# Last LayerNorm stage: inverse roots by VectorE's reciprocal and ScalarE's square root, a sixth batch by adding store, the last batch normalised by VectorE

### What is the reference?

```python
x = x + _layernorm(_attn(_layernorm(x), ...))     # token diffusion, then channel diffusion
x = x + _layernorm(_ffn(_layernorm(x), ...))      # 8 experts, top 2, gelu

def _layernorm(x, axis=-1, eps=1e-05):
    m = jnp.mean(x, axis=axis, keepdims=True)
    v = jnp.var(x, axis=axis, keepdims=True)
    return (x - m) / jnp.sqrt(v + eps)
```

### What was edited?

The power on GpSimd is gone. VectorE adds a reciprocal of (variance + eps) after its two small operations, and ScalarE takes the square root of it, one batch ahead of its normalisations; a first square root on a spare tile stands at the head of ScalarE's part. GpSimd keeps the product for the bias and the issue of the adding stores. `KEPT` goes from 5 to 6, so `X` of batch 5 is stored to `out` early too, and batch 5 leaves by an adding store. The two halves of batch 7 are normalised by VectorE with a subtract and multiply per 128x256, added by VectorE and stored plainly; ScalarE takes only their roots, ahead of batch 6's normalisation. Batch 6 is added by VectorE after them and stored last.

```diff
-KEPT = 5
+KEPT = 6
...
+        for n_own, i in enumerate(BY_DVE):
+            b, c, n = CHUNKS[i]
+            sp.wait_ge(own_added, n_own + 1)
+            sp.dma_start(ov[b][:, c:c + n, :], T[:, b, c:c + n, :]).then_inc(stored, 16)
+        for i in BY_ACT[BY_STORE:]:
...
-            var, nmean, r, bias = (R[:, q, b, c:c + n] for q in range(4))
-            pool.wait_ge(var_ready, 2 * i + 2)
-            g.tensor_tensor(r, var, half[:, 0:n], ALU.pow).then_inc(roots, 1)
-            pool.wait_ge(roots, i + 1)
-            g.tensor_tensor(bias, nmean, r, ALU.mult).then_inc(scaled, 1)
+            if i in BY_ACT:
+                _, nmean, r, bias = (R[:, q, b, c:c + n] for q in range(4))
+                pool.wait_ge(roots, i + 1)
+                g.tensor_tensor(bias, nmean, r, ALU.mult).then_inc(scaled, 1)
...
-            v.tensor_scalar_add(R[:, 0, b, c:c + n], MV[:, b, c:c + n, 1], EPS).then_inc(var_ready, 1)
-            v.tensor_scalar_mul(R[:, 1, b, c:c + n], MV[:, b, c:c + n, 0], -1.0).then_inc(var_ready, 1)
-        for i in range(BY_STORE, len(CHUNKS)):
+            link(v.tensor_scalar_add(R[:, 0, b, c:c + n], MV[:, b, c:c + n, 1], EPS))
+            link(v.tensor_scalar_mul(R[:, 1, b, c:c + n], MV[:, b, c:c + n, 0], -1.0))
+            dve.wait_ge(links, at[0])
+            v.reciprocal(R[:, 0, b, c:c + n], R[:, 0, b, c:c + n]).then_inc(var_ready, 1)
+        for n_own, i in enumerate(BY_DVE):
+            b, c, n = CHUNKS[i]
+            dve.wait_ge(roots, i + 1)
+            for a in range(c, c + n):
+                last = v.tensor_scalar(T[:, b, a, :], YC[:, b, a, :], MV[:, b, a, 0:1], R[:, 2, b, a:a + 1], ALU.subtract, ALU.mult)
+                link(last)
+            dve.wait_ge(links, at[0])
+            v.tensor_tensor(T[:, b, c:c + n, :], T[:, b, c:c + n, :], X[:, C * b + c:C * b + c + n, :], ALU.add
+                            ).then_inc(own_added, 1)
+        for i in BY_ACT[BY_STORE:]:
             add(i)
...
     def scalar(act):
-        for i, (b, c, n) in enumerate(CHUNKS):
+        nc.scalar.activation(warm, warm, ACT.Sqrt)
+
+        def root(i):
+            b, c, n = CHUNKS[i]
+            act.wait_ge(var_ready, i + 1)
+            nc.scalar.activation(R[:, 2, b, c:c + n], R[:, 0, b, c:c + n], ACT.Sqrt).then_inc(roots, 1)
+
+        root(0)
+        for i in BY_ACT:
+            b, c, n = CHUNKS[i]
+            if i + 1 < len(BY_ACT):
+                root(i + 1)
+            else:
+                for j in BY_DVE:
+                    root(j)
             act.wait_ge(scaled, i + 1)
```

More of the change, by code:

```diff
@@ L1172, in program @@
             inner.close()
-            last = stage3(nc, make(apart), X, HALF[:, :, :].rearrange("p a c -> p (a c)"), ys, out, y_sent, y_rows, x_kept)
+            last = stage3(nc, make(apart), X, WARM[:, :], ys, out, y_sent, y_rows, x_kept)
             block = apart.enter_context(nc.Block())
@@ L1836, in stage2, with stage3 @@
     return y_sent, y_rows, Experts(sync, gpsimd, scalar, vector, tensor)
-def stage3(nc, made, X, half, ys, out, y_sent, y_rows, x_kept):
+def stage3(nc, made, X, warm, ys, out, y_sent, y_rows, x_kept):
     f32 = mybir.dt.float32
@@ L1851, in stage3 @@
     loaded = [sem(f"y_loaded{b}") for b in range(B)]
+    BY_ACT = [i for i, (b, _, _) in enumerate(CHUNKS) if b < B - 1]
+    BY_DVE = [i for i, (b, _, _) in enumerate(CHUNKS) if b == B - 1]
     var_ready, scaled, normed, roots = sem("var_ready"), sem("scaled"), sem("normed"), sem("roots")
+    own_added = sem("own_added")
     added, stored, out_added, links = sem("added"), sem("stored"), sem("out_added"), sem("finish_links")
```

### What did one profiled run look like?

The page is one execution under the profiler, slowest core; times in us unless marked ns, Lnnn a source line. Parts: engine busy times, 40 slices in busy tenths (PEclk is TensorE's granted clock), DMA queues, the critical chain, the costliest instruction groups (busy, mean ns, idle before and its releaser), DMA issues.

```text
span 5397.6 us, 16809 instructions
## 1 busy us (share of the span) xinstructions
PE 5349.5 (99%) x5468; PEld 3157.8 (59%) x5468; DVE 673.9 (12%) x1882; ACT 766.1 (14%) x1125; POOL 381.4 (7%) x347
## 2 busy tenths in 40 slices
PE   9999999999999999999999999999999999999997
PEld 3133334344253442434488788877777777778886
DVE  1001100111101111011111111111111111111112
ACT  1211111111111111111111111111111111111112
POOL 1000000000000000001001111000000000001001
DMA  2101010010100111010000011111100000011112
GB/s 83 47 15 47 13 50 20 3 47 20 50 17 6 47 59 37 21 44 24 25 21 24 17 29 33 28 28 28 28 25 25 25 25 25 23 25 41 41 39 66
DMA packets 57694, 171.10 MB, mean 32 GB/s; under 512 B 10384, under 2 KB 26896, under 8 KB 51728
## 3 DMA queue, kind: packets, MB, share of 16 engines
q1 hardware_dynamic: 38698, 137.99, 7.7%
q0 software_dynamic: 18768, 31.76, 3.1%
q10 hardware_dynamic: 150, 0.41, 0.0%
HBM read 98.55 MB, written 71.57 MB: 32 GB/s over the span
## 4 chain that ended last, share of the span: by engine, by line
PE 99%; POOL 0%; DMA 0%; ACT 0%; DVE 0%; issue 0%; SPq 0%; ACTq 0%; POOLq 0%
PE PH L1765 23%; PE PO L984 13%; PE PS L1001 13%; PE PB L1064 9%; PE PY L1796 7%; PE PY L1801 6%; PE PB L1796 4%; PE PY L1797 4%; PE PA L1051 3%; PE PA L1032 3%; PE PB L1797 2%; PE PT L1776 2%; PE PB L1098 2%; PE PB L1125 2%; PE PA L1041 1%; PE PA L1150 1%
## 5 line engine op out<-in xcount | busy, mean ns | idle before, releaser
L1765 PE MATMUL PH<-XP,W1P 128*128 128x512 f32 (+1 forms) x1104 | 1254.6, 1497 | 0.0
L1765 PEld LDWEIGHTS PH<-XP,W1P 128*128 128x128 f32 x1104 | 919.8, 920 | 310.5 <-issue 310.5
L984 PE MATMUL PO<-E,VA 128*32 128x512 f32 x1024 | 723.2, 2778 | 0.0
L1001 PE MATMUL PS<-OPB,OPA 102*128 102x512 bf16 x512 | 686.0, 1628 | 0.0
L1001 PEld LDWEIGHTS PS<-OPB,OPA 102*128 102x128 bf16 x512 | 101.8, 221 | 879.8 <-issue 879.8
L1796 PE MATMUL PY<-W2P,HP 128*128 128x512 f32 x288 | 501.7, 1742 | 0.0
L608 ACT ACTIVATE E<-PS,VV 128x1024 f32<-128x1024 f32 x256 | 285.5, 1115 | 1116.4 <-PE PS L1001 1116.4
L1064 PE MATMUL PB<-WB,OTN 128*128 128x256 f32 x256 | 344.2, 1707 | 0.0
L1801 PE MATMUL PY<-W2P,HP 128*128 128x256 f32 x480 | 331.9, 1049 | 0.0
L1796 PEld LDWEIGHTS PY<-W2P,HP 128*128 128x128 f32 x288 | 263.2, 914 | 106.8 <-issue 106.8
L1801 PEld LDWEIGHTS PY<-W2P,HP 128*128 128x128 f32 x480 | 323.0, 939 | 3.5 <-issue 3.5
(11 more groups left out here) (245 smaller groups left out, 3557.7 us busy)
## 6 DMA issues: line engine op xcount, KB each, us to landing
expert_rows<-ZERO SPq DMA_DIRECT2D x8, 4160.0 KB, 12.0
WG<-experts SPq DMA_DIRECT2D x23, 1152.0 KB, 5.1
WG<-experts SPq DMA_DIRECT2D x23, 1028.0 KB
OPB<-q_parts SPq DMA_DIRECT2D x192, 64.0 KB
q_parts<-QP SPq DMA_DIRECT2D x48, 128.0 KB
OPA<-q_parts SPq DMA_DIRECT2D x31, 192.0 KB
choice_rows<-ZERO SPq DMA_DIRECT2D x1, 5120.0 KB, 14.2
X<-x SPq DMA_DIRECT2D x8, 512.0 KB, 7.5
```

The lines of the kernel that those rows point to most:

```text
L984: i = t.matmul(PO[32 * h:32 * h + 32, :], VA[:, par, 2 * jp + jc, 4 * g + h, :], E[:, s % 2, h, jc, :], start=(jp == 0 and jc == 0), stop= ...
L1001: ins = t.matmul(PS[:, u % 2, jc, :], OPA[0:KA, m, key:key + P], OPB[0:KA, m, hh * N:hh * N + N], start=True, stop=True)
L1765: last = m.matmul(PH[:, u % BANKS, at:at + w], W1P[:, a, k * HID + c * P:k * HID + c * P + P], XP[:, o, k, 0:w], start=(k == 0 and (a, o) ...
```

### How fast was the old version?

| | |
|---|---|
| timed runs, median of 3 (lowest, highest) | 1066.82 us (1065.74, 1068.17) |
| span of the profiled execution | 5397.6 us |
| last matmul ends (profiled) | 5361.5 us |
| rows of the last unit have landed, loads of the third stage issued | 5366.7 us |
| last VectorE add ends | 5393.8 us |
| granted TensorE clock, mean | 1.000 |
| TensorE busy over the span | 99% |

### What happened to the run time?

About level: a run takes 0.27% more time than it did.

The changed kernel takes 1070.28 us (median of 20 runs), the kernel before 1068.38 us measured beside it (20 runs; the 1066.82 us ahead of the prediction was the median of the first three). The medians differ by 1.9 us. The ratio taken over all the runs is 1.0027, with a 95% interval of 1.0014 to 1.0040: slower, by about 2.9 us (1.5 to 4.3).

What follows compares the result with a forecast made beforehand. The prediction took DMA transfers to bound the last stage. To 1066.82 us it added 1.2 for the sixth adding store and 0.4 for the later start, less 0.1 from the compute chain: +1.5, so 1068.3 us, range 1065.6 to 1070.3.

Steps and rivals of the forecast that it cites:

- What binds the stage: Stage after the last matmul, some 36 us without TensorE: bounded less by arithmetic than by transfers, DMA share 0.95 to 1.09.
- The sixth adding store: Last stage: turning one more 512 KB batch from plain to adding takes 2.6 us of all DMA engines, not 1.4; +1.2 us.
- The later first adding store: Start of last stage: batch 0 waits for batch 1's root, store issued near 5377.1, not 5376.3; DMA idle some 0.4 us.
- The chain of compute: Last stage: pitch stays about 2.35 us; last add about 5393.2, not 5393.83, with 512 KB behind it, not 256; -0.1 us.
- The sum: Whole kernel: +1.2 for one more adding store, +0.4 for its later start, -0.1 from compute, +1.5 us in all.
- the band of 0.2% that was called likeliest: Whole kernel: time within 0.2% of the kernel before, chance 0.62; slower 0.28, faster 0.10.
- The strongest way to the other side: Last stage: DMA share is queueing, last batch's plain halves slip in beside adding stores, ScalarE's earlier end shows; 1.5 us saved, 1065.3.

### Why was the prediction off?

**Main cause.** The last stage, some 30 us without TensorE, is bound by its transfers, and the change gives them more work and a later start. A store that adds into `out` moves about 200 GB/s over all DMA engines, a plain one about 400. With the adding taken out of the six stores and nothing else changed (the result then lacks the residual), the stage fell from 33.5 to 28.7 us. With only the number of adding stores put back from six to five it fell to 31.5 us, with only the next batch's root taken later to 32.6 us, and with both to 30.9 us, at a ratio of 0.9994 (0.9976 to 1.0011) to the kernel before. The old kernel with six adding stores and no other change has a stage of 33.4 us instead of 30.2. So the larger cost is the sixth adding store (1.7 to 3.3 us by these pairs), the smaller one the later start (0.6 to 0.9 us). These are single profiles, and two profiles of the kernel before gave 30.2 and 30.9 us. The timed runs set apart from the changed kernel only the kernel with both edits and the one without the adding; of either edit alone they can't tell (ratios 1.0009 and 1.0023, with intervals that overlap the changed kernel's).

**What binds the stage: right.** The prediction read the DMA share of 0.95 to 1.09 as real saturation and not as queueing. With five adding stores in the changed kernel the last VectorE add ended 1.1 us later and the end came 2.0 us sooner; a stage bound by its compute would have done the opposite.

**The sixth adding store, forecast at 1.2 us: this term was mis-sized, and with it the outcome.** The 1.2 us was 2.6 us of DMA for an adding store less 1.4 for a plain one. Measured were 2.0 us (taken out of the changed kernel), 1.7 us (the same with the root taken later) and 2.5 to 3.3 us (put into the old one). The work was forecast about right: put into the old kernel, the sixth adding store raised the DMA share times the length of the stage from 29.0 to 30.4 us. The step that failed is to take this work for the time, as if all DMA engines stayed busy to the end. In the last 3 us of the stage the share was 0.70 in the old kernel (profiled at the usual speed), 0.11 in the old kernel with six adding stores and 0.29 in the changed one. The plain stores of the last batches used to be issued when the adding stores were nearly through and landed in 2.5 to 4.7 us; now they share the engines with the sixth adding store, which itself lands 9.7 us after its issue, and they take 6.7 to 7.4 us. What holds back the last stores while the engines are mostly idle stays open; the traces don't show whether a few engines lag.

**The later first adding store, forecast at 0.4 us of hole: right in mechanism, its size not settled.** ScalarE takes the second batch's root ahead of the first batch's normalisation, so the first adding store is issued 7.0 us after the first statistics instead of 6.0. The DMA fell to 45 and 143 GB/s in two stretches of 1 us behind the loads, at a share of 0.79 and 0.81. With the root moved behind the third normalisation the issue came at 5.5 us, the lowest 2 us rose from 92 to 178 GB/s (kernel before: 174) and the stage was 0.9 us shorter; with five adding stores the same move took the lowest 2 us from 137 to 190 GB/s and saved 0.6 us. Both differences lie above 0.4, but by less than two profiles of one kernel lie apart (0.7 us).

**The chain of compute, forecast as 0.6 us shorter at the last add: the direction was right, the size too small, and the last step of it right.** The time from one batch to the next fell from 2.35 to 2.19 us and did not stay at about 2.35: a root was put at 0.25 us of ScalarE and costs it 0.11, as the next normalisation starts that soon after it. VectorE, with the reciprocal, takes 2.19 us per batch too (2.00 before), so a still cheaper root would by this have brought nothing more. The last add came 1.4 us earlier (25.7 against 27.1 us after the first load's issue). None of it was seen at the end: 7.8 us passed from the last add to the end, where 3.8 had, and with both costs taken out again the stage (30.9 us) was no shorter than the kernel before's (30.2 and 30.9). The 0.1 us that the sum credits to the chain is too small for these profiles to show.

**The sum.** It was +1.5 us; about +2.9 us were measured in the timed runs. Twice the forecast, and at 0.27% outside the band of 0.2% that was called likeliest (the interval runs from 0.14% to 0.40%). The direction of both costs was right; the size of the larger one was not. The strongest way to the other side (the DMA share being queueing, 1.5 us saved) did not occur.

**On the adding.** The Trainium skill, DMA: Bandwidth & Descriptors, section Rules for kernel authors, says that an accumulating DMA reads its destination and writes it later. A second pass over the same bytes agrees with the two rates here, 200 against 400 GB/s, and with the stage of 28.7 us once the adding is taken out.

### What carries over to other kernels?

A store that adds in the DMA saves an engine an addition, but cost the DMA engines about twice a plain store here (200 against 400 GB/s); in this stage, where they had no time to spare, that was a loss. Read the DMA share of the very stretch before work is moved to or from an engine: where it was near 1.0, a shorter chain of compute gained nothing, and what counted was the work in the queues and, less, the first adding store's start. Turn that share into time with care: share times length gives the work, but the stage ends when the last store has landed, and here that cost about as much again (1.8 us beside 1.5). Looking one batch ahead made the first batch wait for the producer's next turn (ScalarE waited 1.99 us here); put the look-ahead late in the batch before.

### What was not expected of the hardware?

- A 512 KB adding store landed 5.8 to 9.7 us after its issue in the changed kernel; the same store without adding took 2.9 us (median).
- One more adding store lengthened the stage by 1.7 to 3.3 us, where rate times bytes gave 1.2. In the old kernel the work of the DMA engines grew by only 1.5 us of the 3.3; beside it the plain stores landed later (256 KB in 5.8 us instead of 2.6), and the share of the last 3 us fell from 0.70 to 0.11.
- Vector, scalar and DMA work of the last stage took nearly the same time in the profile whose whole execution was five times as long (30.9 us) as in one at the usual speed (30.2 us).
